# Feed-forward values kept in PSUM, its background work in set slots, and a new order of the same operations in the mixer

## The chip, the cores and the metric

The kernel runs on one core of one Trainium2 chip. The time is the device time of that core in microseconds (us), from its first to its last instruction and what lies around them. Engines are named as in the profile: PE is TensorE (PEld its weight loads), DVE is VectorE, ACT is ScalarE, POOL is GpSimd, SP is SyncE, which only issues DMAs here.

## The reference

A layer with two branches on the same normalised input, 8 sequences of 256 tokens, 256 features (2048 tokens in all):

```
xn = layernorm(x)
out = x + mixer(xn) + ffn(xn)

mixer: z, xbc, dt = split(xn @ W_in)         # 4096 | 4096 + 128 + 128 | 64 columns
       xbc = silu(causal_conv1d(xbc, 4 taps)) ; x, B, C = split(xbc)
       dt  = softplus(dt + bias)
       Y[i] = sum_{j<=i} (C_i . B_j) * exp(cs_i - cs_j) * dt_j * x_j      # per head, 64 heads of 64
       y = (Y + D*x) * silu(z) ; y = y * rsqrt(mean(y*y)) * norm_w ; out = y @ W_out

ffn, 6 times:  h = gelu(x @ W1.T + B1) ; x = h @ W2.T + B2 + x ; layernorm after each but the last
```

Everything is float32. Matrix products run as three products of two parts each: a value v is split in a high part (a copy in the type fp32r) and a low part (v minus the high part), and high x high, high x low and low x high are added up.

## The kernel before, in words

Three stages follow each other: `prepare` (layer norm, B, C, dt, and the first mixer tile's projections), `mlp` (the feed-forward) and `mix` (the mixer). Each engine has its own instruction list, written out in program order; engines meet only through semaphores. So an instruction that waits holds up all that stands behind it on its engine.

**Feed-forward.** 6 layers x 4 blocks of 512 tokens x 8 hidden tiles of 128 give 192 slots; `slots` calls each engine's `step(m, l, b, j)` for all of them. In slot m PE runs `second_product` (12 matmuls of 256 columns, L1405 to L1407, into four banks `p2`) of hidden tile m, and `first_product` (6 matmuls of 512 columns, L511, into two banks `p1`) of hidden tile m+8. ACT runs `hidden_tile` of m+8: gelu from PSUM to the SBUF tile `h` (L1432), then the high part (L1436). DVE runs `h_lo` of m+8: the low part (L1521), both operands in SBUF. When a block's eight slots are over, DVE adds the residual (`sums`, L1533), takes moments, POOL gives the inverse deviation (L1303), DVE normalises (L1551), PE transposes in slot 3 (L1391, two banks `p3`), DVE scales into the SBUF tile `xf` (`x_full`, L1563), ACT and DVE make its high and low parts (L1444, L1571). PE may overwrite `p2` only when `sums` has read it, and `p1` when the gelu of two tiles earlier is done. ACT also splits the next layer's weights, POOL takes their low parts and forms the residual rows.

**Background in the feed-forward.** For each of the mixer's 32 tiles, five slots apart from slot 8 on (`background(m)`: phases 0 to 4), one of the mixer's four token blocks gets its decay unit here: DVE computes exponents (`exponents`, L1593, 8 `tensor_scalar` instructions from SBUF to SBUF), ACT takes two exponentials of 768 columns (`decays`, L1478, between two table loads, since gelu has another table), POOL multiplies by the matrix C.B (`times_g`, L1325), SP stores to `dec_units`. Projection and output weights are split too (`split_w`, `split_o`, `split_low`), through one buffer for each half, and stored.

**Mixer.** 32 tiles of 128 channels (2 heads). `steps` calls `step(c)`; in a step each engine works on tiles c-1, c and c+1. Per tile: PE projects x and z (`project_x`, `project_z`, 4 blocks each, L511); ACT does tap 0 of the convolution (`conv0`, L869), DVE the other three (`taps`, L527), ACT the silu's (L878, L887); PE transposes x (`tokens`, L773), ACT copies it out (`copy_tokens`, L928); DVE makes exponents for three blocks (L1004, with `floor` in PSUM as a tensor operand), ACT the exponentials (`decays`, L897 to L907), POOL the product with C.B (`times_g`, L705), and PE uses it in `outputs(c, b, s)` (L795; block 3 comes by DMA from the background's units); DVE adds D*x and gates (L1019, L1032); ACT squares and takes the high part (`square`, `high`), POOL adds the squares and takes the low part (`add_square` L713, `low` L695); PE multiplies by W_out (`output_rows`, L813 to L815) two tiles later, DVE adds up (`add_rows`, L1048). SP loads next rows of cumulated sums (`srow`) once the decays of the tile before have read them.

## Time and profile before

| | us |
|---|---|
| median of 2 runs | 1858.68 (1858.42 to 1858.95) |
| profiled execution | 1856.85 |
| its span, first to last instruction | 1855.1 |
| `prepare` | 0 to 76.72 |
| `mlp` | 76.72 to 877.05 |
| `mix` | 877.05 to 1855.1 |
| granted TensorE clock, mean | 0.915 of 2.4 GHz |
| busy: PE, DVE, ACT, POOL | 1535, 1297, 1200, 1115 |

How to read it: an engine's busy time is the time in which at least one of its instructions ran; "idle before" is time in which it had none, put down to the engine whose signal ended it. The two long stages repeat a pattern, so the question in each is how long a repetition takes and which engine waits in it. PE's clock falls to half when it has stood still for some time, so a PE wait costs more than its own length. The same profile shows a matmul of 512 columns start every 0.23 us at the full clock and every 0.43 us at the half.

### The profile page before, as it was taken

How to read it: one execution, taken by the hardware profiler on the slowest of the kernel's cores; microseconds unless marked ns; L12 is line 12 of the kernel's file. 1: busy time of each engine (PE TensorE's matmuls, PEld its weight loads, DVE VectorE, ACT ScalarE, POOL GpSimd, SP SyncE). 2: the span in 40 equal slices, each digit the busy share in tenths (PEclk: the TensorE clock that was granted, in tenths of full speed). 3: DMA queues.
4: the chain of work that ended last, by engine and by line, in shares of the span. 5: the costliest groups of instructions: out<-in, count | busy, mean ns of one | idle time of the engine just before them, and what ended most of it. 6: DMA issues, size and time to landing. Idle time of an engine off the chain costs nothing.

```text
span 1855.1 us, 27400 instructions
## 1 busy us (share of the span) xinstructions
PE 1535.0 (83%) x9432; PEld 1277.2 (69%) x9432; DVE 1296.9 (70%) x2364; ACT 1200.2 (65%) x2004; POOL 1114.6 (60%) x753
## 2 busy tenths in 40 slices
PE   6697877697786887678789889898988989898896
PEld 4586766686775776667567767676766767676775
DVE  7667766776877777652777777767777776777764
ACT  6556646557665566543667677686767768686771
POOL 4255545555655656540567676777767677676765
PEclk9898888889898898889889999999999999999998
DMA  3353434344443443333523242333424242342422
GB/s 134 133 146 101 138 135 119 127 143 147 140 148 108 145 153 117 123 125 104 162 82 126 75 137 73 127 99 112 120 80 137 83 130 87 113 125 87 137 85 87
DMA packets 116154, 220.18 MB, mean 119 GB/s; under 512 B 20080, under 2 KB 36720, under 8 KB 114160
## 3 DMA queue, kind: packets, MB, share of 16 engines
q1 hardware_dynamic: 116016, 218.44, 37.4%
q8 instruction: 75, 1.23, 0.3%
q14 instruction: 63, 0.52, 0.1%
HBM read 157.57 MB, written 60.82 MB: 118 GB/s over the span
## 4 chain that ended last, share of the span: by engine, by line
PE 22%; POOL 19%; issue 7%; ACT 3%; DVE 1%; DMA 0%; POOLq 0%; SPq 0%; ACTq 0%; DVEq 0%
PE mix_pab L511 16%; POOL mix_dec L705 15%; PE mix_py L795 4%; POOL mix_glo L695 2%; POOL mix_sqacc L713 2%; PE mix_pt L773 1%; ACT mix_dec L904 1%; ACT mix_dec L907 1%; PE mix_pt L823 0%; DMA mix_wlo<-w_split 0%; DVE mix_acc L1064 0%; ACT mix_dec L897 0%; POOLq L544 0%; ACT mix_xtok L928 0%; DVE mix_xt L527 0%
## 5 line engine op out<-in xcount | busy, mean ns | idle before, releaser
L705 POOL TENSOR_TENSOR mix_dec<-mix_dec,gmat 128x768 f32<-128x768 f32 x192 | 349.5, 1836 | 83.3 <-ACT mix_dec L897 52.0
L1521 DVE TENSOR_TENSOR mlp_hlo<-mlp_h,mlp_hhi 128x512 fp32r<-128x512 f32 x192 | 190.6, 1000 | 241.8 <-ACT mlp_hhi L1436 225.6
L1405 PE MATMUL mlp_p<-mlp_w2hi,mlp_hhi 128*128 128x256 f32 x768 | 233.3, 304 | 100.7 <-DVE mlp_u L1533 88.8
L795 PE MATMUL mix_py<-mix_dec,mix_xtok 128*64 128x256 f32 (+1 forms) x2048 | 207.8, 341 | 94.5 <-POOL mix_dec L705 92.8
L695 POOL TENSOR_TENSOR mix_glo<-mix_yg,mix_ghi 128x512 fp32r<-128x512 f32 x128 | 164.7, 1287 | 184.3 <-ACT mix_ghi L938 184.3
L1432 ACT ACTIVATE mlp_h<-mlp_p,mlp_b1c 128x512 f32<-128x512 f32 x192 | 131.7, 686 | 177.8 <-PE mlp_p L511 143.7
L795 PEld LDWEIGHTS mix_py<-mix_dec,mix_xtok 128*64 128x64 f32 x2048 | 129.4, 139 | 167.0 <-POOL mix_dec L705 100.1
L1004 DVE SCALAR_TENSOR_TENSOR mix_dec<-mix_srow,tokpar,mix_floor 128x128 f32<-128x128 f32 (+1 forms) x768 | 238.7, 372 | 6.3 <-DMA mix_srow<-cs_rows 6.3
L1405 PEld LDWEIGHTS mlp_p<-mlp_w2hi,mlp_hhi 128*128 128x128 f32 x768 | 158.8, 207 | 117.0 <-issue 70.5
L1406 PE MATMUL mlp_p<-mlp_w2lo,mlp_hhi 128*128 128x256 f32 x768 | 229.3, 299 | 0.0
L1407 PE MATMUL mlp_p<-mlp_w2hi,mlp_hlo 128*128 128x256 f32 x768 | 229.2, 298 | 0.0
L511 PE MATMUL mix_pab<-xhi,mix_whi 128*128 128x512 f32 x496 | 219.1, 442 | 8.4 <-DMA mix_wlo<-w_split 5.8
L511 PE MATMUL mlp_p<-xhi,w1hi 128*128 128x512 f32 x384 | 165.8, 432 | 68.8 <-ACT mlp_h L1432 67.9
L511 PE MATMUL mix_pab<-xlo,mix_whi 128*128 128x512 f32 x496 | 207.0, 417 | 0.0
L511 PE MATMUL mix_pab<-xhi,mix_wlo 128*128 128x512 f32 x496 | 205.3, 414 | 0.0
L1593 DVE TENSOR_SCALAR mlp_unit<-mlp_srow,tokpar 128x256 f32<-128x256 f32 (+1 forms) x256 | 173.5, 738 | 6.8 <-DMA dec_units<-mlp_unit 6.8
L527 DVE SCALAR_TENSOR_TENSOR mix_xt<-mix_pab,mix_conv,mix_xt 128x1020 f32<-128x1020 f32 (+2 forms) x96 | 122.0, 1271 | 71.1 <-ACT mix_xt L869 69.3
L713 POOL TENSOR_TENSOR mix_sqacc<-mix_sqacc,mix_sq 128x512 f32<-128x512 f32 x124 | 157.7, 1283 | 21.9 <-ACT mix_sq L919 21.9
L1406 PEld LDWEIGHTS mlp_p<-mlp_w2lo,mlp_hhi 128*128 128x128 f32 x768 | 159.2, 207 | 7.3
L527 DVE SCALAR_TENSOR_TENSOR xt<-mix_pab,mix_conv,xt 128x1020 f32<-128x1020 f32 (+2 forms) x90 | 114.4, 1272 | 68.6 <-ACT xt L869 66.9
L511 PE MATMUL mlp_p<-xlo,w1hi 128*128 128x512 f32 x384 | 161.6, 421 | 0.0
L511 PE MATMUL mlp_p<-xhi,w1lo 128*128 128x512 f32 x384 | 161.6, 421 | 0.0
(145 smaller groups left out, 3904.0 us busy)
## 6 DMA issues: line engine op xcount, KB each, us to landing
mix_srow<-cs_rows SPq DMA_DIRECT2D x192, 256.0 KB, 4.8
dec_units<-mlp_unit SPq DMA_DIRECT2D x64, 384.0 KB, 2.3
mix_dec<-dec_units SPq DMA_DIRECT2D x32, 768.0 KB, 7.8
mlp_srow<-cs_rows SPq DMA_DIRECT2D x64, 256.0 KB, 4.8
mlp_wraw<-w_xz SPq DMA_DIRECT2D x31, 256.0 KB, 3.0
w_split<-mlp_bhi SPq DMA_DIRECT2D x31, 256.0 KB, 2.1
w_split<-mlp_blo SPq DMA_DIRECT2D x31, 256.0 KB, 2.5
mix_whi<-w_split SPq DMA_DIRECT2D x31, 256.0 KB, 4.7
```

Source lines behind the costliest of these rows:

```text
L511: last = pe.matmul(dst, w[:, k, :], x[:, k, cols], start=(i == 0), stop=(i == len(passes) - 1))
L527: return dve.scalar_tensor_tensor(d[:, :, k:SEQ], s[:, :, 0:SEQ - k], weight, d[:, :, k:SEQ], ALU.mult, ALU.add)
L695: pool.tensor_tensor(glo[:, t.par, cols(b)], yg[:, b, :], ghi[:, t.par, cols(b)].bitcast(F32), ALU.subtract).then_inc(glo_done, 1)
L705: pool.tensor_tensor(d, d, g, ALU.mult).then_inc(g_done, 1)
L713: pool.tensor_tensor(sqacc[:, cols(b)], sqacc[:, cols(b)], sq[:, b % 2, :], ALU.add).then_inc(sq_added, 1)
L795: last = pe.matmul(py[b % 2][hp, i], xtok[:, b % 2, 2 * s + j, hp], ring(c, b)[:, s, h, m], start=(j == 0), stop=(j == 1))
L1004: last = dve.scalar_tensor_tensor(ring(c, b)[:, s, h, k], srow[:, b, h, i], tokpar[:, tile, HPT * c + h:HPT * c + h + 1], floor[:, 0:1].br ...
L1405: pe.matmul(dst, hhi[:, j, k], w2hi[:, j, :], start=(j == 0), stop=False)
L1406: pe.matmul(dst, hhi[:, j, k], w2lo[:, j, :], start=False, stop=False)
L1407: last = pe.matmul(dst, hlo[:, j, k], w2hi[:, j, :], start=False, stop=(j == KH - 1))
L1521: dve.tensor_tensor(hlo[:, j, :], h[:, j % HB, :], hhi[:, j, :].bitcast(F32), ALU.subtract).then_inc(hlo_done, 1)
L1593: last = dve.tensor_scalar(unit[:, s, hd, seg], srow[:, k % 2, hd, i], tokpar[:, tile, HPT * k + hd:HPT * k + hd + 1], -CAP, ALU.subtract, ...
```

## The change

In the feed-forward:

- `h` and `xf` are gone. Gelu is written back in place to its PSUM bank, of which there are now four (`p1`, HB = 4); high and low parts are taken from there. PE may refill a bank when `h_lo` of four tiles earlier is done, not when a gelu is.
- The block's four sums share two banks (`p2`), the transposes have one bank (`p3`), used in slots 2 and 5, and `x_full` writes in place there. `floor` takes the eighth bank.
- DVE is two slots behind (LAG = 2): in slot m it takes the low part of tile m+6.
- Background exponents become `scalar_tensor_tensor` with the bound `floor` read from PSUM. The two exponentials of a tile become one of 1536 columns. Units and raw weights are double and triple buffered, and the low part of a weight is written over its raw value.
- The background's work stands in fixed slots of each layer: six tiles a layer (`UNIT_SLOTS`, `WEIGHT_SLOTS`), no longer every five slots.
- DVE no longer waits for the layer-norm columns before its first low part. The copy of xn to DRAM is made in eight pieces, block by block, not in two at the start.

In the mixer the four orders in `step` are rewritten; each engine has the same operations. SP issues the load of the D column after the units' load, not first.

```diff
+LAG = 2
+SPLITS = 3
+WEIGHT_SLOTS = {(0, 2): 0, (0, 6): 1, (1, 2): 2, (1, 6): 3, (2, 2): 4, (3, 2): 5}
+UNIT_SLOTS = {(0, 2): 0, (0, 4): 1, (1, 2): 2, (1, 4): 3, (2, 3): 4, (3, 3): 5}
...
-        p1 = [ps(f"p1{i}") for i in range(2)]
-        p2 = [ps(f"p2{i}") for i in range(4)]
-        p3 = [ps(f"p3{i}") for i in range(2)]
+        p1 = [ps(f"p1{i}") for i in range(HB)]
+        p2 = [ps(f"p2{i}") for i in range(2)]
+        p3 = ps("p3")
+        floor = ps("floor")
...
-                wait_past(pe, gelu_done, KH * n + j - 1)
+                wait_past(pe, hlo_done, KH * n + j - HB + 1)
...
-                act.activation(h[:, j % HB, :], p1[j % 2][:], ACT.Gelu,
+                act.activation(p1[j % HB][:], p1[j % HB][:], ACT.Gelu,
...
-                dve.tensor_tensor(hlo[:, j, :], h[:, j % HB, :], hhi[:, j, :].bitcast(F32),
+                dve.tensor_tensor(hlo[:, j, :], p1[j % HB][:], hhi[:, j, :].bitcast(F32),
...
-            def decays(k, s):
-                act.wait_ge(bg_arg_done, SPB * k + s + 1)
-                d = unit[:, s].rearrange("p h i -> p (h i)")
+            def decays(k):
+                act.wait_ge(bg_arg_done, SPB * (k + 1))
+                d = unit[:, k % 2].rearrange("p s h i -> p (s h i)")
                 act.activation(d, d, ACT.Exp, scale=-1.0).then_inc(bg_dec_done, 1)
...
-                        last = dve.tensor_scalar(
-                            unit[:, s, hd, seg], srow[:, k % 2, hd, i],
-                            tokpar[:, tile, HPT * k + hd:HPT * k + hd + 1], -CAP,
+                        last = dve.scalar_tensor_tensor(
+                            unit[:, k % 2, s, hd, seg], srow[:, k % 2, hd, i],
+                            tokpar[:, tile, HPT * k + hd:HPT * k + hd + 1],
+                            floor[:, 0:1].broadcast_to([P, seg.stop - seg.start]),
                             ALU.subtract, ALU.max)
...
             def step(m, l, b, j):
...
+                if older(l, b) and j == 0:
+                    x_lo(*older(l, b), 1)
+                if m + KH - LAG < NL * NB * KH:
+                    h_lo(m + KH - LAG)
                 if prior and j == 0:
+                    variances(*prior)
+                if prior and j == 1:
                     normalised(*prior)
-                if prior and j == 3:
-                    x_full(*prior)
+                if prior and j in (2, 5):
+                    x_full(*prior, (j - 2) // 3)
                 if prior and j == 4:
-                    x_lo(*prior)
+                    x_lo(*prior, 0)
```

Of the mixer's new `step` orders, in PE's, whose first five calls are on tile c-2 or c-3 and then `project_x(c - 1, 2)` and `project_x(c - 1, 3)`:

```diff
+                outputs(c - 2, 1, 0)
+                outputs(c - 2, 1, 1)
+                outputs(c - 2, 2, 0)
+                outputs(c - 2, 2, 1)
+                tokens(c - 2, 3)
+                project_z(c - 1, 0)
...
+                project_x(c, 0)
+                outputs(c - 2, 3, 0)
+                tokens(c - 1, 0)
+                project_x(c, 1)
...
+                output_rows(c - 1, 0)
+                output_rows(c - 1, 1)
```

The beginning of ACT's, and a piece from the middle of DVE's:

```diff
+                silu_z(c, 3)
+                square(c - 1, 0)
+                decays(c, 0, 1)
                 conv0(c + 1, 0)
                 conv0(c + 1, 1)
...
+                taps(c + 2, 0, 1)
...
+                add_rows(c + 1, 0)
+                taps(c + 2, 0, 2)
+                taps(c + 2, 0, 3)
+                add_dx(c, 3)
+                exponents(c + 2, 0, 0)
```

Where it moves instructions, first POOL in the mixer, one tile in the steady part. L705 (L709 after) is `times_g`, L695 (L699) `low`, L713 (L717) `add_square`. Before:

```order
L705 TENSOR_TENSOR mix_dec<-mix_dec,gmat 128x768 x4
L695 TENSOR_TENSOR mix_glo<-mix_yg,mix_ghi 128x512
L705 TENSOR_TENSOR mix_dec<-mix_dec,gmat 128x768
L713 TENSOR_TENSOR mix_sqacc<-mix_sqacc,mix_sq 128x512
L695 TENSOR_TENSOR mix_glo<-mix_yg,mix_ghi 128x512
L705 TENSOR_TENSOR mix_dec<-mix_dec,gmat 128x768
L713 TENSOR_TENSOR mix_sqacc<-mix_sqacc,mix_sq 128x512 x2
```

With the change:

```order
L709 TENSOR_TENSOR mix_dec<-mix_dec,gmat 128x768 x5
L699 TENSOR_TENSOR mix_glo<-mix_yg,mix_ghi 128x512
L717 TENSOR_TENSOR mix_sqacc<-mix_sqacc,mix_sq 128x512
L699 TENSOR_TENSOR mix_glo<-mix_yg,mix_ghi 128x512 x2
L709 TENSOR_TENSOR mix_dec<-mix_dec,gmat 128x768
L717 TENSOR_TENSOR mix_sqacc<-mix_sqacc,mix_sq 128x512 x2
```

The last product of a tile, for block 2, stood behind two low parts and a square of the tile before; now five products run together ahead of these, and the sixth is the first product of the next tile.

The second place is DVE in the feed-forward, where a block begins (`sums`, L1533 before, L1571 after; `h_lo` L1521 and L1559; `x_lo` L1571 and L1605; moments L1540, L1544, L1546 and L1578, L1582, L1584; normalising L1551 and L1589; `x_full` L1563 and L1598). Before:

```order
L1533 TENSOR_TENSOR mlp_u<-mlp_p,mlp_res 128x256 x4
L1521 TENSOR_TENSOR mlp_hlo<-mlp_h,mlp_hhi 128x512
L1540 BN_STATS mlp_stats<-mlp_u 128x6 x4
L1544 BN_AGGR mlp_mv<-mlp_stats 128x2 x4
L1546 TENSOR_SCALAR mlp_vare<-mlp_mv 128x4
L1521 TENSOR_TENSOR mlp_hlo<-mlp_h,mlp_hhi 128x512
L1551 TENSOR_SCALAR mlp_u<-mlp_u,mlp_mv,mlp_rstd 128x256 x4
L1521 TENSOR_TENSOR mlp_hlo<-mlp_h,mlp_hhi 128x512 x2
```

With the change:

```order
L1571 TENSOR_TENSOR mlp_u<-mlp_p,mlp_res 128x256 x4
L1605 TENSOR_TENSOR xlo<-mlp_p,xhi 128x512
L1559 TENSOR_TENSOR mlp_hlo<-mlp_p,mlp_hhi 128x512
L1578 BN_STATS mlp_stats<-mlp_u 128x6 x4
L1582 BN_AGGR mlp_mv<-mlp_stats 128x2 x4
L1584 TENSOR_SCALAR mlp_vare<-mlp_mv 128x4
L1559 TENSOR_TENSOR mlp_hlo<-mlp_p,mlp_hhi 128x512
L1589 TENSOR_SCALAR mlp_u<-mlp_u,mlp_mv,mlp_rstd 128x256 x4
L1559 TENSOR_TENSOR mlp_hlo<-mlp_p,mlp_hhi 128x512
L1598 TENSOR_SCALAR mlp_p<-mlp_p,mlp_gbc 128x512
```

The second half of the low part of x of two blocks ago (L1605) now stands between the sums and the low parts, the low parts are those of two slots earlier, and all of them read PSUM.

## Rows read from the trace of the kernel before

**Rows 1.** Stretches: length; PE, PEld, DVE, ACT, POOL busy; clock; DMA share; GB/s.

```profile
76.72:96.04 19.32, 13.94 (x49) 10.81 (x49) 4.52 (x6) 11.48 (x22) 5.01 (x7) 0.82 0.97 369
96.04:860.45 764.41, 601.16 (x3473) 531.98 (x3472) 529.63 (x871) 458.52 (x703) 411.59 (x267) 0.88 0.40 128
877.05:905.19 28.14, 17.74 (x92) 12.60 (x92) 16.77 (x35) 14.58 (x24) 10.95 (x8) 0.72 0.73 215
905.19:1794.31 889.12, 796.15 (x5233) 632.63 (x5234) 657.07 (x1267) 647.56 (x1140) 625.46 (x417) 0.96 0.35 106
1794.31:1855.10 60.79, 44.17 (x292) 37.84 (x291) 27.55 (x57) 20.80 (x39) 33.19 (x23) 0.84 0.28 91
```

**Rows 2.** PE in order of time: start, us; second_product's first matmul of two neighbouring slots.

```profile
98.86 0.28 PE L1405 MATMUL mlp_p<-mlp_w2hi,mlp_hhi 128*128 128x256 f32 x1
...
101.68 0.28 PE L1405 MATMUL mlp_p<-mlp_w2hi,mlp_hhi 128*128 128x256 f32 x1
```

**Rows 3.** The stretch 98 to 118, columns as in Rows 1.

```profile
98.00:118.00 20.00, 20.00 (x129) 18.05 (x128) 10.53 (x9) 9.65 (x16) 12.00 (x6) 1.00 0.79 175
```

**Rows 4.** Waits from 120 to 770: waiting, waited for, total us, times, longest.

```profile
DVE mlp_hlo L1521 <- ACT mlp_hhi L1436: 168.7, 67, 12.7
...
PE mlp_p L1405 <- DVE mlp_u L1533: 82.4, 18, 7.7
...
PE mlp_p L511 <- ACT mlp_h L1432: 62.3, 25, 11.3
```

**Rows 5.** Groups by line and shape, whole run: busy us, mean ns; idle before.

```profile
L1521 DVE TENSOR_TENSOR mlp_hlo<-mlp_h,mlp_hhi 128x512 fp32r<-128x512 f32 x192 | 190.6, 1000 | 241.8 <-ACT mlp_hhi L1436 225.6 <-DMA mlp_gbc<-ln_cols 15.9
...
L897 ACT ACTIVATE mix_dec<-mix_dec 128x768 f32<-128x768 f32 x96 | 80.5, 838 | 4.3 <-DVE mix_dec L1004 4.0
...
L527 DVE SCALAR_TENSOR_TENSOR mix_xt<-mix_pab,mix_conv,mix_xt 128x1020 f32<-128x1020 f32 x32 | 40.9, 1279 | 69.3 <-ACT mix_xt L869 69.3
...
L1391 PE MATMUL mlp_p<-ident,mlp_u 128*128 128x128 f32 x160 | 20.7, 272 | 0.0
...
L411 DVE TENSOR_TENSOR xlo<-prep_bank,xhi 128x512 fp32r<-128x512 f32 x8 | 5.1, 682 | 0.7 <-ACT xhi L346 0.7
```

**Rows 6.** The background's exponents on the page, both shapes together.

```profile
L1593 DVE TENSOR_SCALAR mlp_unit<-mlp_srow,tokpar 128x256 f32<-128x256 f32 (+1 forms) x256 | 173.5, 738 | 6.8 <-DMA dec_units<-mlp_unit 6.8
```

**Rows 7.** DVE in order of time: four exponents, twice; the mixer's eight with PSUM bound.

```profile
409.24 6.40 DVE L1593 TENSOR_SCALAR mlp_unit<-mlp_srow,tokpar 128x256 f32<-128x256 f32 x4
...
416.16 0.99 DVE L1593 TENSOR_SCALAR mlp_unit<-mlp_srow,tokpar 128x256 f32<-128x256 f32 x4
...
882.66 2.42 DVE L1004 SCALAR_TENSOR_TENSOR mix_dec<-mix_srow,tokpar,mix_floor 128x256 f32<-128x256 f32 x8 [5.48 <-DMA mix_srow<-cs_rows]
```

**Rows 8.** POOL in order of time, beside the first of these.

```profile
408.79 2.78 POOL L1312 TENSOR_TENSOR mlp_res<-mlp_u,mlp_grow 128x1024 f32<-128x1024 f32 x1 [1.92 <-DVE mlp_u L1551]
```

**Rows 9.** ACT in order of time: table load, and two neighbouring gelus.

```profile
421.33 1.28 ACT L1478 ACT_TABLE_LOAD   x1
...
425.51 0.69 ACT L1432 ACTIVATE mlp_h<-mlp_p,mlp_b1c 128x512 f32<-128x512 f32 x1
...
426.75 0.68 ACT L1432 ACTIVATE mlp_h<-mlp_p,mlp_b1c 128x512 f32<-128x512 f32 x1
```

**Rows 10.** PE in order of time, mixer: at full clock, and around its wait in the same tile.

```profile
1026.06 0.39 PE L511 MATMUL mix_pab<-xhi,mix_whi 128*128 128x512 f32 x1
...
1052.12 0.87 PE L795 MATMUL mix_py<-mix_dec,mix_xtok 128*64 128x256 f32 x8 [3.07 <-POOL mix_dec L705]
...
1054.20 0.63 PE L511 MATMUL mix_pab<-xlo,mix_whi 128*128 128x512 f32 x1
```

**Rows 11.** POOL in order of time, ahead of that wait's end.

```profile
1049.04 1.26 POOL L695 TENSOR_TENSOR mix_glo<-mix_yg,mix_ghi 128x512 fp32r<-128x512 f32 x1 [1.67 <-ACT mix_ghi L938]
1050.26 1.80 POOL L705 TENSOR_TENSOR mix_dec<-mix_dec,gmat 128x768 f32<-128x768 f32 x1
```

**Rows 12.** DMA issues by line: times, KB each, median us from issue to landing.

```profile
mix_srow<-cs_rows SPq DMA_DIRECT2D x192, 256.0 KB, 4.8
```

420 lines of the change are left out of this document (208 added, 212 removed).

## The prediction

> **What bounds the kernel now.** I read the busy time by stretch first [rows 1]. Two stretches hold 1653.5 of the span's 1855.1 us: 184 slots of the feed-forward in 764.41 us, 4.15 a slot, and 30 tiles of the mixer in 889.12, 29.64 a tile. In neither is an engine full. Per slot PE is busy 3.27, DVE 2.88, ACT 2.49, POOL 2.24; per tile 26.5, 21.9, 21.6 and 20.8. The mean clock is 0.88 and 0.96, so part of PE's busy time is run at 1.2 instead of 2.4 GHz. The time lies in waits, then, and in the clock that falls behind them.
>
> Next, what PE needs when nothing holds it. Two neighbouring slots at the start of the feed-forward are 2.82 us apart [rows 2]; in that stretch PE is busy 20.00 of 20.00 us at a clock of 1.00 [rows 3]. So 2.82 is PE's own length of a slot.
>
> Then who waits. In the feed-forward [rows 4] PE stood 82.4 us for DVE's sums, 18 times, 4.6 us each, and 62.3 us for gelu, while DVE stood 168.7 us for ACT's high parts. That is a ring, in which each engine arrives late by turns. DVE is the odd one: its low parts take 1000 ns on average where both operands lie in SBUF, against 682 for the same operation with one in PSUM [rows 5], and its background exponents sum to 173.5 us [rows 6]. Four of these took 6.40 us once and 0.99 another time [rows 7]; during the slow four POOL worked on SBUF too [rows 8]. The mixer's eight, whose bound lies in PSUM, took 2.42 [rows 7].
>
> In the mixer PE stops once a tile, 3.07 us for POOL's last product, and then runs matmuls of 0.63 instead of 0.39 us [rows 10]. POOL had the input of that product long before; it stood first for 1.67 us in front of a low part of the tile before and then worked on it [rows 11].
>
> **The change, part by part.** The sum is made against the profiled execution, 1856.85 us, which is 1.8 below the median of the runs shown, 1858.68.
>
> *Feed-forward, DVE.* 192 low parts go from 1.000 to 0.682 us, -61 us of DVE's work; the 40 low parts of x, by the same two rows, -13. Exponents go from 173.5 to 32 x 2.42 = 77, -96. DVE falls from 530 to about 360 us, 1.96 a slot. None of this is on the path by itself; its worth is that DVE reaches the sums in time.
>
> The pair of four slow and four fast exponents [rows 7] prices the choice of form: undisturbed, the old one would need 2 x 0.99 = 2.0 us a tile, less than 2.42. The Trainium skill, VectorE: DVE Perf Modes, section Why PSUM operands drop a tier, says that an operand in PSUM takes the fast two-port mode away from fp32; by that rule alone the new form costs 32 x 0.44 = 14 us more of DVE instead of 96 less. The trace agrees on the undisturbed four, but its mean over all 256 instructions, 738 ns [rows 6], is what the kernel pays.
>
> *Feed-forward, ACT.* One exponential of 1536 columns lies between 0.84 us (one row of 768) and 1.68 (two) [rows 5]; I take 1.5, as the elements stay. Table loads remain two a tile at 1.28 [rows 9]. Gelu into PSUM I leave at 0.69; no row has that destination, and a step of 0.1 either way is 19 us of ACT's work, under cover. A gelu and a high part take 1.24 [rows 9]. The heaviest block, a layer's first, has 8 x 1.24 + 4 x 1.28 + 2 x 1.5 and some six further passes of at most 0.62: 21.8 us, against PE's 8 x 2.82 + 1.04 of transposes [rows 5] = 23.6. ACT fits, barely. With four banks PE may be up to three slots, 8.5 us, ahead of DVE's low part, and one tile's lump on ACT (two loads and the exponential, 4.1 us) is shorter. With two banks it was not covered.
>
> *Feed-forward, PE.* Its instructions are the same. `sums` starts when the last second product ends and needs to free only one bank before PE is through with the first product of 1.4 us, so this wait should nearly go. What is late next is the chain through the moments, POOL and the normalising to the transposes, now in slot 2, and x_lo of the block before, in front of DVE's low parts. I charge 0.8 us for each of 23 blocks; the bounds are 0 and the 4.6 of today. So 184 x 2.82 = 519, transposes 20 x 1.04 = 21, waits 18: 558 instead of 764, **-206** (bounds -224 and about -118).
>
> *Feed-forward, start and queues.* DVE's first wait goes (15.9 us [rows 5]), but ACT's steps, each with a weight's high part, set this stretch; with four banks PE finishes its eight first products sooner: **-2** (0 to -5). On SP the same bytes go out, the copy of xn in eight pieces; the stores of units and weights stand past the loads of later tiles, with a second and third buffer behind them, and a row load of 4.8 us [rows 12] has a whole tile's distance. POOL issues the same products, behind ACT's one exponential rather than its first of two: half an exponential later, under a slot's slack. Both at nothing; if POOL's 2.24 a slot were no longer covered, each 0.1 would cost 18 us.
>
> *Mixer.* No work changes, only who stands behind whom. The product PE waited for now stands ahead of the low parts and squares, so 3.07 us of wait and the slow matmuls behind it go. PE's floor: 26.5 busy less what half clock costs. 0.96 on average means half clock for 8% of 29.64 us, 2.4 us, which lose 1.2: 25.3. If none of that loss were in the busy time, 26.5. I take 25.7: the floor and 0.4 for small waits; 30 x (29.64 - 25.7) = **-118** (bounds -130 and, if the wait only moves, 0). DVE, ACT and POOL with 22, 22 and 21 us lie beside it. The next late link is the first half of the taps. Between the end of project_x(c,1) and the start of project_x(c,2) PE has two output_rows at 1.4 (second product's length), three half outputs at about 0.75 (0.87 [rows 10] less the overlap), two transposes at 0.5: 6.0 us. In it must fit conv0 (at most the 0.84 of L897), three taps at 1.28 [rows 5], one add_rows (0.69, as L411) and the hand-overs: 5.4 and something. It fits with half a microsecond. Exponents of block 0 stand next, and their row load is issued only after decays(c,0,1).
>
> SP's D column moves behind the units' load; it is needed by add_dx only a tile later. Start and end of the mixer, 28.1 and 60.8 us [rows 1], I leave.
>
> Sum: 1856.85 - 206 - 2 - 118 = 1531.
>
> **Rivals.**
> *A, the mixer's links are too short.* ACT's conv0 stands behind a table load and a decay, the taps behind it, the exponents behind a DMA of 4.8 us. If one link is 1.8 us late per tile, a tile takes 27.5: 1531 + 54 = 1585. For it: half a microsecond of slack. Against: each of the three engines is under 22 us of 25.7.
> *B, banks held too long.* PE now waits for DVE's low part, not ACT's gelu. If in each block PE stands 3 us more, with 1.3 us of slow clock behind (as the mixer's 3.07 us cost about 1.2): 23 x 4.3 = 99, 1630. For it: ACT at 92% of the heaviest block. Against: it is heavy in two blocks of four.
> *C, POOL is not what slows DVE.* Then DVE keeps its 530 us, plus 14 by the undisturbed four, 2.96 a slot, more than PE's 2.93, and slots come to about 3.3: +68, 1599. The same section of VectorE: DVE Perf Modes in the Trainium skill would stand behind this. Against: 6.40 against 0.99 for the same four instructions.
> *D, slower than before.* DVE's x_lo stands in front of h_lo and waits for ACT's high part of x, which stands behind a gelu that waits for PE's first product, which waits for h_lo. Once ACT is more than three slots late this closes: first product, gelu, high part, low part and second product run one after another, 1.4 + 0.69 + 0.62 + 0.68 + 1.43 and hand-overs, 5.2 us a slot, 184 x 5.2 = 957: 1857 + 193 - 118 = 1932. It decides from 5.0 us a slot, where it eats the mixer's gain and 37 us more.
>
> **How the numbers follow.** Forecast 0.54, A 0.18, B 0.13, A and B together (1684) 0.05, C 0.05, D 0.02, and 0.03 that the stages keep their waits and the time stays within 2%. Two per cent, 37 us, is about what a measurement of this kernel can tell from no change. Predicted 1531. The forecast alone runs from 1500 (floor of PE everywhere: 224 + 5 + 130 off) to 1560. The range 1497 to 1620 holds it, A, C and part of B. Faster by over 2%: 0.95; within: 0.03; slower: 0.02.
>
> **What would show it.** Low parts of 0.68 us and exponents of 2.4 us a tile with no long ones; slots at 2.82 to 3.0 us; PE's wait for the sums under 1 us a block; a feed-forward of about 595 us. In the mixer a tile of 25.5 to 26, no PE wait on POOL, clock near 1.00 in both. The prediction is wrong if PE waits for DVE's low part in each block (B), if PE's wait turns up at project_x or at an output (A), or if low parts stay near 1000 ns (C).

## The result and the profile after

| | before | after |
|---|---|---|
| median of 2 runs, us | 1858.68 | 1495.31 (1493.44 to 1497.17) |
| profiled execution's span | 1855.1 | 1491.7 |
| mean granted clock, share of 2.4 GHz | 0.915 | 0.983 |

The ratio is 0.8045, with a 95% interval from 0.8002 to 0.8088: 363 us less. The forecast was 1531, and the range, 1497 to 1620, ends 1.7 us above the time. The direction held, and so did most of the mechanisms; the saving was forecast 37 us too small, and most of that lies in one term, the mixer's tile. All times here are of executions in one state; a fourth execution of e6_h_sbuf, 3925 us long at a granted clock of 0.36, is left out.

The page of the profile after: busy time by engine (share of the span, instructions), and the granted clock in 40 slices, in tenths:

```profile
PE 1412.4 (95%) x9432; PEld 1198.7 (80%) x9432; DVE 1151.7 (77%) x2365; ACT 1180.1 (79%) x1973; POOL 1074.5 (72%) x753
...
PEclk9799999999999999989999999999999999999997
```

PE is busy 95% of the span instead of 83%. The same view by stretch as [rows 1] (columns: stretch, its length, busy time and instructions of PE, PEld, DVE, ACT and POOL, granted clock, DMA share, GB/s):

```profile
0.00:92.61 92.61, 62.77 (x249) 49.46 (x250) 62.54 (x131) 56.56 (x96) 32.53 (x40) 0.89 0.39 125
92.61:646.02 553.41, 537.53 (x3455) 481.43 (x3454) 375.73 (x869) 435.64 (x670) 373.07 (x267) 1.00 0.56 181
646.02:690.90 44.88, 29.08 (x203) 24.55 (x201) 21.79 (x48) 17.33 (x28) 13.85 (x10) 0.85 0.63 205
690.90:1434.38 743.48, 739.29 (x5233) 605.23 (x5234) 661.74 (x1256) 648.21 (x1140) 618.68 (x413) 1.00 0.41 126
1434.38:1491.70 57.32, 43.77 (x296) 38.05 (x295) 29.93 (x64) 22.34 (x40) 36.35 (x26) 0.86 0.30 97
```

The stretches have the same ends as before, the start of the first second product, the end of the 184 slots, and the starts of the z projections of the mixer's tiles 1 and 31. Against [rows 1]:

| stretch | before | after | difference | forecast |
|---|---|---|---|---|
| to the first second product | 96.04 | 92.61 | -3.4 | -2 |
| 184 slots | 764.41 | 553.41 | -211.0 | -206 |
| end of feed-forward, mixer's start | 44.74 | 44.88 | +0.1 | 0 |
| 30 tiles | 889.12 | 743.48 | -145.6 | -118 |
| mixer's end | 60.79 | 57.32 | -3.5 | 0 |
| sum | 1855.1 | 1491.7 | -363.4 | -326 |

In both long stretches PE is now the bound: it is busy 537.5 of 553.4 us and 739.3 of 743.5, at a clock of 1.00 in both.

What PE still waits for, from 20 us to the mixer's start (the view of waits; total, times, longest):

```profile
PE mlp_p L1430 <- DVE mlp_u L1589: 14.7, 10, 1.8
...
PE mlp_p L514 <- DVE mlp_hlo L1559: 3.0, 1, 3.0
...
PE mlp_p L1444 <- DVE mlp_u L1571: 1.2, 5, 0.3
```

In the 30 tiles:

```profile
PE mix_pab L514 <- DVE mix_xt L530: 1.7, 1, 1.7
PE mix_pt L777 <- ACT mix_xt L882: 1.5, 1, 1.5
PE mix_pt L777 <- ACT mix_xtok L932: 1.4, 1, 1.4
```

Left out are `prepare`'s waits and 11.8 us for the split weights at the mixer's start. The 1.7 ends where the stretch begins, at 690.90, the other two by 713.60; with one more of 0.3 for taps they all lie in the first tile. The 82.4 us for the sums and the 62.3 for gelu of [rows 4] are 1.2 and nothing (the 3.0 for a bank come once, ahead of the first slot); what is late next are the normalised rows ahead of the transposes, as the prediction named them. In the mixer POOL isn't waited for any more, against once a tile in [rows 10].

DVE and ACT by form in the 184 slots (busy us, mean ns of one), the lines that answer to [rows 5, 6, 9]:

```profile
L1559 DVE TENSOR_TENSOR mlp_hlo<-mlp_p,mlp_hhi 128x512 fp32r<-128x512 f32 x185 | 125.6, 683 | 70.1 <-ACT mlp_hhi L1474 70.1
L1470 ACT ACTIVATE mlp_p<-mlp_p,mlp_b1c 128x512 f32<-128x512 f32 x184 | 122.2, 664 | 108.6 <-PE mlp_p L514 108.2
L1474 ACT CAST mlp_hhi<-mlp_p 128x512 fp32r<-128x512 f32 x184 | 108.1, 588 | 5.8
L1627 DVE SCALAR_TENSOR_TENSOR mlp_unit<-mlp_srow,tokpar,mlp_floor 128x256 f32<-128x256 f32 (+1 forms) x256 | 85.8, 407 | 0.0
L1515 ACT ACTIVATE mlp_unit<-mlp_unit 128x1536 f32<-128x1536 f32 x32 | 47.6, 1489 | 0.4
L1515 ACT ACT_TABLE_LOAD x32 | 41.1, 1283 | 0.6
```

And the spread of the first and the fourth line over the whole run (ns: least, median, most):

```profile
L1559 DVE TENSOR_TENSOR mlp_hlo<-mlp_p,mlp_hhi x192: 672/681/694, 84.6 to 650.4; 128x512 fp32r<-128x512 f32 x192
L1627 DVE SCALAR_TENSOR_TENSOR mlp_unit<-mlp_srow,tokpar,mlp_floor x256: 337/408/480, 97.5 to 596.9; 128x256 f32<-128x256 f32 x128
```

Low parts take 683 ns (forecast 682), the one exponential 1489 (forecast 1.5 us), the exponents 85.8 us in all, 2.68 a tile (forecast 77 and 2.42). No single low part took over 694 ns and no single exponent over 480.

### The profile page after: what moved, and what is told of

The parts are those of the page before. It is cut to its first block, busy times and chain, and to the rows that moved or that the text cites. A ratio compares the mean times of both kernels' runs of the same rounds, so it can differ in the third digit from the quotient of the medians.

```text
span 1491.7 us, 27124 instructions
## 1 busy us (share of the span) xinstructions
PE 1412.4 (95%) x9432; PEld 1198.7 (80%) x9432; DVE 1151.7 (77%) x2365; ACT 1180.1 (79%) x1973; POOL 1074.5 (72%) x753
## 4 chain that ended last, share of the span: by engine, by line
PE 51%; DVE 2%; ACT 1%; issue 1%; POOL 0%; DMA 0%; SPq 0%; POOLq 0%; DVEq 0%; ACTq 0%
PE mix_pab L514 23%; PE mix_py L799 11%; PE mix_pt L777 4%; PE mix_po L817 4%; PE mix_po L818 4%; PE mix_po L819 4%; DVE mix_xt L530 1%; DMA mix_srow<-cs_rows 0%; PE mix_pt L827 0%; DVE mix_dec L1008 0%; DVE xt L530 0%; POOL mix_dec L709 0%; DVE mix_acc L1068 0%; POOLq L547 0%; ACT xt L873 0%
## 5 line engine op out<-in xcount | busy, mean ns | idle before, releaser
L709 POOL TENSOR_TENSOR mix_dec<-mix_dec,gmat 128x768 f32<-128x768 f32 x192 | 353.0, 1855 | 131.3 <-ACT mix_dec L901 71.9
L1444 PE MATMUL mlp_p<-mlp_w2hi,mlp_hhi 128*128 128x256 f32 x768 | 219.3, 286 | 1.2 <-DVE mlp_u L1571 1.2
L514 PE MATMUL mix_pab<-xhi,mix_whi 128*128 128x512 f32 x496 | 204.7, 413 | 14.6 <-DMA mix_wlo<-w_split 11.8
L1470 ACT ACTIVATE mlp_p<-mlp_p,mlp_b1c 128x512 f32<-128x512 f32 x192 | 127.5, 664 | 111.7 <-PE mlp_p L514 111.3
L1559 DVE TENSOR_TENSOR mlp_hlo<-mlp_p,mlp_hhi 128x512 fp32r<-128x512 f32 x192 | 130.4, 683 | 81.9 <-ACT mlp_hhi L1474 81.9
L799 PE MATMUL mix_py<-mix_dec,mix_xtok 128*64 128x256 f32 (+1 forms) x2048 | 188.1, 331 | 3.4 <-ACT mix_xtok L932 2.7
L699 POOL TENSOR_TENSOR mix_glo<-mix_yg,mix_ghi 128x512 fp32r<-128x512 f32 x128 | 164.7, 1299 | 4.5 <-ACT mix_ghi L942 4.5
L717 POOL TENSOR_TENSOR mix_sqacc<-mix_sqacc,mix_sq 128x512 f32<-128x512 f32 x124 | 159.4, 1299 | 2.6 <-ACT mix_sq L923 2.6
L514 PE MATMUL mlp_p<-xhi,w1hi 128*128 128x512 f32 x384 | 152.3, 397 | 4.0 <-DVE mlp_hlo L1559 3.0
L1364 POOL TENSOR_TENSOR mlp_unit<-mlp_unit,gmat 128x768 f32<-128x768 f32 x64 | 117.7, 1846 | 52.5 <-ACT mlp_unit L1515 52.5
L1444 PEld LDWEIGHTS mlp_p<-mlp_w2hi,mlp_hhi 128*128 128x128 f32 x768 | 144.6, 188 | 9.7 <-POOL mlp_w2lo L1338 3.3
L817 PE MATMUL mix_po<-mix_ohi,mix_ghi 128*128 128x256 f32 x512 | 147.7, 288 | 3.1 <-DVE mix_acc L1052 3.0
L1445 PEld LDWEIGHTS mlp_p<-mlp_w2lo,mlp_hhi 128*128 128x128 f32 x768 | 144.8, 189 | 6.3
```

The costliest lines, as they stand in the source:

```text
L514: last = pe.matmul(dst, w[:, k, :], x[:, k, cols], start=(i == 0), stop=(i == len(passes) - 1))
L699: pool.tensor_tensor(glo[:, t.par, cols(b)], yg[:, b, :], ghi[:, t.par, cols(b)].bitcast(F32), ALU.subtract).then_inc(glo_done, 1)
L709: pool.tensor_tensor(d, d, g, ALU.mult).then_inc(g_done, 1)
L717: pool.tensor_tensor(sqacc[:, cols(b)], sqacc[:, cols(b)], sq[:, b % 2, :], ALU.add).then_inc(sq_added, 1)
L799: last = pe.matmul(py[b % 2][hp, i], xtok[:, b % 2, 2 * s + j, hp], ring(c, b)[:, s, h, m], start=(j == 0), stop=(j == 1))
L817: pe.matmul(dst, ghi[:, e, r], ohi[:, q % 2, e, :], start=(e == 0), stop=False)
```

## Experiments

All times are medians in us, with lowest and highest run, beside runs of the kernel before on the same chip. That kernel had medians of 1854.0 to 1859.8 us on the different chips, so differences between times from two chips are good to some 4 us.

**The two halves alone.** e1_mixer is the kernel before with the five new orders of the mixer; e2_ffn is the changed kernel with the old ones.

> The kernel before with the mixer of the changed kernel (its five orders), the feed-forward left as it was. Theory 1, the two stages' savings are separate: 30 tiles at 24.8 instead of 29.64 us and a tail 3.5 us shorter, 1859 - 145 - 3.5 = 1710 us, feed-forward stretch 764. Rival, the stages are coupled (the units and split weights that the feed-forward stores, or the clock it leaves): a tile of more than 25.2 us, total above 1722. The forecast's own price of the mixer, 25.7 a tile, would be 1741.

> The changed kernel with the mixer of the kernel before: the feed-forward part of the change alone. Theory 1, separate savings: 184 slots in about 553 us instead of 764, start 3.4 us shorter, mixer tile 29.6: 1859 - 211 - 3 = 1645 us. Rival, coupled stages: more than 8 us off that.

Measured: 1705.08 (1704.16 to 1706.88) and 1647.18 (1643.56 to 1647.56), with the kernel before at 1854.3. The halves save 149.2 and 207.1, together 356.3, where both at once save 363.4 (361.0 on another chip, r_after below). The 5 to 7 us between them are within two such differences. The stretches are sharper: in e1 30 tiles take 743.02 us (912.48 to 1655.50), in e2 the slots take 553.7 and the tiles 889.04. The lines are e2's:

```profile
92.30:646.00 553.70, 537.85 (x3456) 481.80 (x3455) 376.06 (x869) 436.98 (x673) 373.78 (x268) 1.00 0.56 182
694.51:1583.55 889.04, 796.08 (x5233) 632.74 (x5233) 657.00 (x1266) 647.65 (x1140) 625.18 (x417) 0.96 0.34 106
```

In e1 the feed-forward's last second products come about 1 us later than in the kernel before (872.7 against 871.6 us). So each long stage keeps its length whatever the other does, and the two can be studied apart.

**One edit on POOL.**

```diff
+                times_g(c, 2, 0)
+                times_g(c, 2, 1)
                 low(c - 1, 2)
-                times_g(c, 2, 0)
                 add_square(c - 1, 2)
                 low(c - 1, 3)
-                times_g(c, 2, 1)
                 add_square(c - 1, 3)
```

> The kernel before with one edit on POOL in the mixer: the last two products (times_g(c,2,0) and (c,2,1)) stand ahead of low(c-1,2) and add_square(c-1,2). Theory 1, that place in POOL's queue is the whole of PE's wait: the 3.0 us of wait a tile and the half clock behind it go, the tile falls to 24.8 to 25.4, the total to 1859 - 30 x 4.2 to 4.8 = 1715 to 1732. Rival, the wait passes to the next link of the old orders (ACT's high parts, DVE's exponents): the tile stays above 27, the total above 1780, and PE shows waits on ACT or DVE, or still on POOL's product with POOL itself waiting.

Measured: 1729.67 (1722.37 to 1732.89), ratio 0.9321 (0.9292 to 0.935). This edit gives 124.6 of the 149.2 us of all five orders. In 28 tiles PE is busy all but 1.75 us, and 711.11 / 28 = 25.40 a tile:

```profile
957.17:1670.03 712.86, 711.11 (x4931) 572.85 (x4930) 610.29 (x1177) 602.26 (x1064) 589.34 (x393) 1.00 0.40 124
```

The rival falls: no other link of the old orders was short. And the tile is 712.86 / 28 = 25.46 us, not 24.83.

**How long is a tile that nothing holds?** e4_light_pool takes e3 and cuts POOL's low parts and additions of squares to 8 columns of 512; the rest of both is left out.

> As e3_pool_order, and POOL's low parts and additions of squares in the mixer work on 8 columns of 512 (the other columns of the low parts are zero, and those of the squares' sum are left out). It asks how long a tile is that nothing holds in the old order of PE. Theory 1, the old order and the new one cost PE the same at full clock and the forecast only undersized what half clock took: 24.8 us. Rival 1, as forecast, the half clock took 1.2 us of 26.5: 25.3 us, and what the changed kernel has below that comes from PE's order (9 changes of kind a tile instead of 12). Rival 2, POOL is not the only link: above 26 us with PE waiting for ACT or DVE.

Measured: 1718.76 (1715.7 to 1721.81). The tile is the same as in e3, with POOL at 12.4 us instead of 21:

```profile
950.74:1663.62 712.88, 711.19 (x4931) 572.75 (x4930) 610.31 (x1177) 601.16 (x1064) 345.89 (x392) 1.00 0.40 124
```

So 25.46 is PE's own length in the old order, at full clock and unhindered. The changed kernel's 28 like tiles, 739.08 to 1434.38, take 695.30 us, 24.83 each, with PE busy 694.55. The same 176 matmuls (4931 and 4929 records in 28 tiles) are 0.63 us shorter in the changed kernel. Theory 1 and rival 2 fall. That rival 1 is right in its second half too, and PE's order is what gives the 0.63, isn't shown yet: the changed kernel has five new orders. (Counted as runs of one kind in the trace, the old order has 15 changes of kind a tile and the new one 12; the expectation says 12 and 9, which left out those at the transposes.)

**Is it the grouping?** Start-to-start times summed by kind over ten tiles of the timelines give, per tile, e4 against the changed kernel: output_rows 6.21 and 5.82, outputs 5.93 and 5.73, projections 11.58 and 11.53, transposes 1.73 and 1.75. That points at the groups: output_rows stand in four groups a tile in the old order and in two in the new, outputs in four and three. Two kernels should have shown it from the old side.

```diff
                 output_rows(c - 1, 0)
+                output_rows(c - 1, 1)
                 tokens(c - 1, 1)
-                output_rows(c - 1, 1)
                 tokens(c - 1, 2)
```

and `output_rows(c - 1, 3)` up behind `output_rows(c - 1, 2)`: e12_joined. e13_pe_groups also brings the outputs into three groups and keeps the transposes apart.

> e3_pool_order (the kernel before, two products ahead on POOL) with two lines moved in PE's mixer order: tokens(c-1,1) behind output_rows(c-1,1), output_rows(c-1,3) up to output_rows(c-1,2). PE changes from one kind of work to another 12 times a tile instead of 15, as in the changed kernel. Theory 1, a change of kind costs PE 0.2 us and nothing else separates 25.46 from 24.83: tile 24.8 to 24.9, total 1730 - 28 x 0.6 = 1710 to 1713 us. Rival, the 0.63 us lies elsewhere in the new order (waits, exponents earlier): tile 25.4, total 1729; or the moved rows wait for a low part or a copy, and the tile is longer.

> e3_pool_order (the kernel before, two products ahead on POOL) with PE's mixer order grouped as in the changed kernel: output_rows in two groups a tile instead of four, outputs in three instead of four, and no two token transposes next to each other. Theory 1, what separates 25.46 from 24.83 us a tile is that a broken group of output_rows or outputs costs PE about 0.2 us at its end: 25.46 - 2 x 0.2 - 0.2 = 24.85, total 1730 - 28 x 0.6 = 1713 us. Rival 1, the gain lies elsewhere in the new orders: 25.4, total 1728. Rival 2, the copies of the tokens now come late on ACT, whose order is the old one: waits of PE at tokens or outputs and a tile above 25.5.

Measured: 1748.49 (1744.38 to 1755.72) and 1794.4 (1791.11 to 1796.38), both slower than e3. Both ran into a wait. e12's tile is 26.14 us, of which 0.77 is this one (28 times):

```profile
PE mix_pt L773 <- ACT mix_xtok L928: 21.5, 28, 0.8
```

The transposes have one bank, so the second of two neighbouring `tokens` stands until ACT has copied the first. Without it e12 is at 25.37, only 0.09 below e3: its output_rows, in two groups instead of four, came down from 6.20 to 5.84, but its transposes went up by 0.4, since four of them followed by another four or by an output take 0.56 to 0.59 until the next start, followed by output_rows or a projection 0.35 to 0.42. e13's tile is 27.58, with 1.77 of waits:

```profile
PE mix_pt L773 <- ACT mix_xtok L928: 26.8, 29, 0.9
PE mix_pab L511 <- ACT zt L887: 12.2, 15, 0.8
PE mix_pab L511 <- ACT mix_zt L887: 11.4, 14, 0.8
```

PE's busy time in e13 is 743.21 / 29 = 25.63 a tile, more than e3's 25.40, although its groups are fewer. A matmul that stands last before a wait shows its full length, where its end is otherwise covered by the next: 24 output_rows ahead of a wait for a copy take 3.11 us to their end here, 2.88 in e12 without one, and six projections ahead of a wait 1.64 instead of about 1.40. So e13 can't be read as a test of grouping, and e12's whole tile can't either; only the part of its output_rows can. As kernels they say something else: neither regrouping of PE could be had with ACT's old order.

e15_split puts the question from the other side, in the changed kernel, where ACT, DVE and POOL keep their new orders: PE's groups are broken up again.

```diff
-                tokens(c - 2, 1)
                 outputs(c - 3, 3, 1)
...
                 output_rows(c - 2, 2)
-                output_rows(c - 2, 3)
                 outputs(c - 2, 1, 0)
                 outputs(c - 2, 1, 1)
+                output_rows(c - 2, 3)
...
                 output_rows(c - 1, 0)
+                tokens(c - 1, 1)
                 output_rows(c - 1, 1)
```

> The changed kernel with PE's mixer order broken up again as in the kernel before, all other engines left: output_rows in four groups a tile instead of two, outputs in four instead of three, 15 changes of kind of work instead of 12. The other engines' orders have 2 to 3 us a tile of slack here, so that this is the test of PE's grouping that e12 and e13 were not. Theory 1, each group broken costs PE about 0.2 us: tile 24.83 + 3 x 0.2 = 25.4, as in e3 and e4, total 1495.5 + 18 = 1513 us, PE without waits. Rival 1, grouping is worth nothing: 24.8, 1495 us. Rival 2, the moved rows wait for a low part or hold a bank: PE shows waits, and the tile is above 25.7.

Measured: 1538.83 (1538.42 to 1540.66), above each theory's total, because waits came as well. 26 tiles:

```profile
794.06:1476.50 682.44, 659.17 (x4579) 531.39 (x4578) 576.53 (x1094) 561.87 (x988) 546.92 (x365) 1.00 0.40 121
```

A tile is 26.25 us, of which 0.89 idle, for ACT's `silu_x` and `copy_tokens`, in every second tile each:

```profile
PE mix_pt L777 <- ACT mix_xt L882: 16.3, 13, 1.3
PE mix_pt L777 <- ACT mix_xtok L932: 6.4, 13, 0.5
```

PE is busy 659.17 / 26 = 25.35 us a tile at a clock of 1.00, against 24.81 in the changed kernel. Theory 1 had 25.4 for the tile; rival 2's waits came on top. The timeline of PE shows a broken group (start, duration):

```profile
1015.52 0.63 PE L777 MATMUL mix_pt<-ident,mix_xt 128*128 128x128 f32 x4
1015.90 0.36 PE L817 MATMUL mix_po<-mix_ohi,mix_ghi 128*128 128x256 f32 x1
1016.10 0.28 PE L818 MATMUL mix_po<-mix_olo,mix_ghi 128*128 128x256 f32 x1
1016.22 0.28 PE L819 MATMUL mix_po<-mix_ohi,mix_glo 128*128 128x256 f32 x1
...
1017.29 0.28 PE L819 MATMUL mix_po<-mix_ohi,mix_glo 128*128 128x256 f32 x1
1017.50 2.17 PE L799 MATMUL mix_py<-mix_dec,mix_xtok 128*64 128x256 f32 x24
```

Inside, a matmul starts every 0.12 us; the first, behind a transpose, and the last, ahead of an output, take 0.20 and 0.21 to the next start. In the changed kernel 24 of them stand together; the first, behind a projection, takes 0.12:

```profile
1005.89 0.28 PE L817 MATMUL mix_po<-mix_ohi,mix_ghi 128*128 128x256 f32 x1
1006.01 0.28 PE L818 MATMUL mix_po<-mix_olo,mix_ghi 128*128 128x256 f32 x1
...
1008.65 0.28 PE L819 MATMUL mix_po<-mix_ohi,mix_glo 128*128 128x256 f32 x1
1008.86 1.41 PE L799 MATMUL mix_py<-mix_dec,mix_xtok 128*64 128x256 f32 x14
```

24 take 2.97 us, the broken group of 12 takes 1.60. So a break costs 0.2 us or a little more, inside the busy time, where the view of waits can't show it. Start-to-start times by kind over ten tiles, us a tile, with the waits taken out:

| | e4 | e12 | changed kernel | e15 |
|---|---|---|---|---|
| output_rows | 6.21 | 5.84 | 5.82 | 6.35 |
| outputs | 5.93 | 5.81 | 5.73 | 5.88 |
| projections | 11.58 | 11.58 | 11.53 | 11.54 |
| transposes | 1.73 | 2.15 | 1.75 | 1.62 |

Of e15's 0.55 over the changed kernel output_rows give 0.53 for two more groups, outputs 0.15 for one more (0.05 of that are the ends of matmuls ahead of waits), and the transposes give 0.13 back, as one set of them now stands ahead of output_rows (0.38) instead of outputs (0.53). So PE's order alone is worth 0.5 us or more of the 0.63 a tile.

**What made DVE slow: POOL, or the form of the operands?** e5_exp_sbuf gives the background exponents their old form, e6_h_sbuf puts h back in SBUF, e14_quiet_pool takes e5 and cuts POOL's products and residual passes to 8 columns. e6 changes more than the place of h: h is a ring of three, where there are four banks, and raw and split weights have two buffers instead of three.

```diff
-                        last = dve.scalar_tensor_tensor(
+                        last = dve.tensor_scalar(
                             unit[:, k % 2, s, hd, seg], srow[:, k % 2, hd, i],
-                            tokpar[:, tile, HPT * k + hd:HPT * k + hd + 1],
-                            floor[:, 0:1].broadcast_to([P, seg.stop - seg.start]),
+                            tokpar[:, tile, HPT * k + hd:HPT * k + hd + 1], -CAP,
                             ALU.subtract, ALU.max)
```

```diff
-                act.activation(p1[j % HB][:], p1[j % HB][:], ACT.Gelu,
+                wait_past(act, hlo_done, m - HR + 1)
+                act.activation(h[:, m % HR, :], p1[j % HB][:], ACT.Gelu,
```

> The changed kernel with the feed-forward's background exponents in their old form (tensor_scalar, everything in SBUF, the bound an immediate). Theory 1, POOL's work on SBUF slows DVE's passes that have all operands there: mean well above the 407 ns of now, up to the 738 of before, so DVE +0 to +85 us over the stage, 2.0 to 2.5 a slot, still under PE's 2.8: total 1495 to 1512 us, with long ones (over 1 us) beside POOL. Rival (the forecast's C, the operand in PSUM is what costs): about 250 ns each, DVE 40 us less, total 1490 to 1497.

> The changed kernel with gelu writing SBUF again (a ring of three, paid for with two buffers instead of three for weights and split weights), the bank of the first product freed at the same point as now. Theory 1: low parts back from 683 to about 1000 ns (DVE +60 us, 2.4 a slot), gelu 664 to 686 and high parts 588 to 620 ns (ACT +10 us), and little of it on the path: 1495 to 1515 us. Rival: the low part's duration hangs on the rest of the order, not on where h lies: under 800 ns, total 1495.

> e5_exp_sbuf (exponents in SBUF) with POOL's work in the feed-forward cut: its products for the background units and its two residual passes work on 8 columns, and the exponents' bound is 0, which leaves most of the units and of the residual sums out. POOL falls from 373 us to about 170 in this stage; DVE's and ACT's work stays. Theory 1, POOL's passes are what makes an exponent of 0.27 to 0.34 us last up to 2.5: the mean of 811 ns falls with POOL's work, to 450 to 600. Rival, the long ones come from something else (DVE's own order, DMAs into SBUF, ACT): the mean stays above 700.

Measured: e5 1516.98 (1516.38 to 1518.63), e6 1524.10 (1524.06 to 1526.83), e14 1491.14 (1490.54 to 1491.73). The exponents in e5 (ns: least, median, most; then busy us and mean ns):

```profile
L1627 DVE TENSOR_SCALAR mlp_unit<-mlp_srow,tokpar x256: 273/345/2499, 98.3 to 622.6; 128x256 f32<-128x256 f32 x128
L1627 DVE TENSOR_SCALAR mlp_unit<-mlp_srow,tokpar 128x256 f32<-128x256 f32 (+1 forms) x256 | 189.8, 811 | 0.0
```

In e14:

```profile
L1627 DVE TENSOR_SCALAR mlp_unit<-mlp_srow,tokpar 128x256 f32<-128x256 f32 (+1 forms) x256 | 84.1, 399 | 0.0
```

And e6's low parts:

```profile
L1562 DVE TENSOR_TENSOR mlp_hlo<-mlp_h,mlp_hhi x192: 673/694/2883, 85.2 to 680.1; 128x512 fp32r<-128x512 f32 x192
L1562 DVE TENSOR_TENSOR mlp_hlo<-mlp_h,mlp_hhi 128x512 fp32r<-128x512 f32 x192 | 207.2, 1089 | 65.0 <-ACT mlp_hhi L1477 64.9
```

In e5 the mean is 811 ns, worse than the 738 of before [rows 6], though the median is 345. With POOL's work in the slots cut from 373 to 187 us the mean is 399. POOL is the cause, and most of all its long products and residual passes: the expectation, by share of POOL's time, was 450 to 600. Half of e6's low parts are nearly as quick as those from PSUM, 694 ns or less against 681; their mean is 1089. No run quiets POOL beside them, but the timelines of DVE and POOL agree: of the low parts listed one by one there, 53 are longer than 0.8 us, and all 53 ran beside a POOL instruction; in the changed kernel 141 ran beside one, and none took over 0.69. A long one ends about half a microsecond behind POOL's pass. Here POOL's 1.29 us end at 352.77, and DVE's low part, begun beside it, ends 0.54 us later:

```profile
351.52 1.79 DVE L1562 TENSOR_TENSOR mlp_hlo<-mlp_h,mlp_hhi 128x512 fp32r<-128x512 f32 x1
```

```profile
351.48 1.29 POOL L1360 TENSOR_TENSOR mlp_wraw<-mlp_wraw,mlp_bhi 128x512 fp32r<-128x512 f32 x1 [1.81 <-ACT mlp_bhi L1502]
```

The Trainium skill, SBUF — State Buffer, section Who interferes with whom, says that a DVE instruction with two SBUF inputs contends with a GpSimd instruction that reads SBUF. By the same section of the Trainium skill a DVE instruction in a two-port mode, which `tensor_scalar` can enter, contends with GpSimd too, and whoever issues first holds the shared ports for its whole instruction. And one with at most one SBUF input outside these modes doesn't contend, by that section of the Trainium skill. The traces agree on all three kinds: low parts from SBUF up to 2883 ns, `tensor_scalar` up to 2499, and with an operand in PSUM 694 and 480 at most.

The price of the old form undisturbed is also here: e14's quickest groups of eight exponents take 1.91 us, against 2.68 for the new form. (POOL isn't silent in e14: the mean of its 32 groups is 2.63, the longest 9.53.) So the rule that the prediction set against the change, in the Trainium skill, VectorE: DVE Perf Modes, section Why PSUM operands drop a tier, holds here with 1.91 against 2.68; contention, up to 9 us for eight exponents in e5, is the larger.

What it costs the kernel: e5 +21 us and e6 +28 over the changed kernel's 1495.8, both above the ends of their expectations (1512 and 1515), though DVE has room, 464.5 and 431.5 us of 547. So it isn't DVE's sum; PE waits where single instructions are late. In e5 PE stood 13.0 us for low parts and 10.5 for sums; in e6 26.9 at the transposes (14.7 in the changed kernel), and the stage's clock fell to 0.97. How much of e6's 28 us belongs to its smaller ring and buffers isn't shown.

**Banks, lag, exponentials, slots.** Four single edits of the changed kernel: `LAG = 1`; `HB = 2`; two exponentials of 768 columns; units in the slots (0,3), (1,3), (2,2), (2,4), (3,2), (3,4).

> The changed kernel with VectorE's low parts one slot behind instead of two (LAG = 1). Theory 1: with four banks and early sums the lag is a reserve only: +0 to +10 us, PE's wait at the transposes somewhat longer. Rival: the lag is what frees the sums; without it PE's wait for them comes back with some 3 us a block, 23 x 3 plus slow clock, +70 to +100 us, 1565 to 1595.

> The changed kernel with two banks for the first product instead of four (HB = 2). Theory 1: a bank's round is 1.4 + 0.66 + 0.59 + 0.68 and hand-overs, some 3.6 us of the 5.6 that two slots give; 2.0 us of reserve don't cover a tile's lump on ACT (4.1 us), so PE waits about 2 to 3 us for each of 32 tiles, with half clock behind: +80 to +130 us, 1575 to 1625. Rival: the banks don't matter once DVE is quick, +0 to +10 us.

> The changed kernel with two exponentials of 768 columns a tile instead of one of 1536. Theory 1: 2 x 0.84 instead of 1.49 us, ACT +6 us over the stage, all of it under cover, total 1493 to 1498 us. Rival, ACT is near its limit in a layer's first block and the banks don't cover it: +0.19 x 32 = 6 us or more on the path, 1501 and up.

> The changed kernel with the background units moved to the blocks in which ACT also makes the weights' high parts: one, one, two and two a layer's block instead of two, two, one and one. ACT's sum in the third and fourth block is then 8 x 1.25 + 8 x 0.41 + 2 x 4.06 + 2 x 0.59 and up to 2.3 of split weights, 23 to 25 us against PE's 23.5. Theory 1, ACT now sets these blocks and the ring shows it: 10 blocks x 1 to 2 us, +10 to +25 us. Rival, four banks smooth it over the layer, whose sum hasn't changed: +0 to +5 us.

Measured: 1557.24 (1555.97 to 1559.62), 1578.59 (1577.67 to 1579.71), 1502.54 (1501.29 to 1505.58) and 1527.4 (1524.69 to 1528.52). PE's largest wait in the slots, first e7:

```profile
PE mlp_p L1444 <- DVE mlp_u L1571: 50.0, 20, 3.6
```

e9:

```profile
PE mlp_p L514 <- DVE mlp_hlo L1559: 58.9, 61, 2.7
```

e8:

```profile
PE mlp_p L1430 <- DVE mlp_u L1590: 16.6, 10, 1.9
```

e10:

```profile
PE mlp_p L1430 <- DVE mlp_u L1589: 31.7, 10, 3.5
```

The lag is worth 61 us: without the second slot DVE stands 206.5 us for ACT's high parts, with the sums behind, and PE's wait for the sums comes back, 20 times 2.5 us. My theory 1 falls, the rival's mechanism is the right one, a little smaller than its 70 to 100. The banks are worth 83 us, inside theory 1's 80 to 130, but in 61 waits of 1 us and not in 32 of 2 to 3. Two exponentials cost some 7 us, of which 3 are their own time (50.6 us busy against 47.6): the rival's number, 1501 and up. PE's waits at the transposes grew by only 2 of these 7, and where the rest lies isn't shown. Units in ACT's full blocks cost 32, above theory 1's 25; 17 of them are longer waits at the transposes (31.7 against 14.7), with a clock of 0.97 in the stage instead of 1.00. So ACT had little free room: each edit has its price although the stage's sum of work is nearly unchanged.

**The wait that was left.** e11_later moves the transposes, x_full, x_hi and the first x_lo one slot down:

```diff
-                if j in (2, 5) and before(l, b):
-                    transposes(*before(l, b), (j - 2) // 3)
+                if j in (3, 6) and before(l, b):
+                    transposes(*before(l, b), (j - 3) // 3)
...
-                if j in (3, 6) and before(l, b):
-                    x_hi(*before(l, b), (j - 3) // 3)
+                if j in (4, 7) and before(l, b):
+                    x_hi(*before(l, b), (j - 4) // 3)
```

> The changed kernel with the feed-forward's transposes, x_full, x_hi and the first x_lo one slot later (3 and 6 instead of 2 and 5, and so on). Theory 1, the 14.7 us for which PE stands ahead of the transposes are 20 normalisings that end 0.7 us late, and a slot of 2.8 us covers them: 1495 - 15 to 1495 - 12, 1480 to 1483 us. Rival, the chain's end (x_hi in slot 7, the second x_lo) is then late for the next layer or takes ACT's place ahead of a gelu: 1495 or more.

> The changed kernel once more, beside e11 on the same chip. As before, 1495 us within 3.

> The changed kernel with transposes and what follows them one slot later, beside the changed kernel on the same chip. Theory, the 14.7 us of wait at the transposes go and nothing comes in its place: 13 to 16 us less than the changed kernel. Rival, the 14.5 us between the two runs so far are partly the difference between chips: less than 8.

Measured: 1480.82 (1478.76 to 1482.9), and beside the changed kernel on one chip 1482.62 (1478.59 to 1483.26) against its 1495.76 (1494.35 to 1496.63); ratios to before 0.7981 (0.796 to 0.8003) and 0.8061 (0.8041 to 0.8081). 13.1 us less, at the lower end of the expected 13 to 16: the waits at the transposes (10 of 1.5 us, not the 20 of 0.7 of the expectation) are gone from the trace and nothing stands in their place. PE is busy 545.8 us of 547 from 93 to 640, against 531.1 in the changed kernel:

```profile
93.00:640.00 547.00, 545.82 (x3522) 490.02 (x3521) 367.84 (x875) 440.06 (x676) 373.17 (x267) 1.00 0.58 185
```

This version beats both kernels.

## Why the prediction was right or wrong

- **What bounds the kernel: right.** Nothing was full, the time lay in waits and in the clock behind them. With the waits gone PE is busy 95%, and its clock is 1.00 in both stages.
- **DVE's work: right in kind and size.** Low parts 0.683 (0.682 forecast). Exponents 2.68 us a tile (2.42), so DVE had 376 us, not 360, 2.04 a slot. The reason given, POOL beside it, is shown by e14 for the exponents and by the timelines of e6 for the low parts, and rival C is refuted: its low parts would have stayed at 1.00. (Its price was also reckoned wrong: 184 x 3.3 = 607 us is 49 above the sum's 558, not 68.)
- **ACT: right.** Exponential 1.49 (1.5), two table loads, gelu 0.664 and high part 0.588, both a little quicker than with h in SBUF (0.686 and 0.620 before; e6 0.687 and 0.621). "ACT fits, barely" is borne out by e8 and e10: 3 us more work, or a second unit in a full block, already lengthen the kernel.
- **Feed-forward, PE: right.** (553.4 - 14.7 - 1.2 - 21) / 184 = 2.81 a slot, 2.82 forecast; waits 15.9 us against 18, at the transposes, as named. -211 came, -206 was forecast. That DVE's extra slot was needed for it (e7, 61 us) the prediction hadn't priced: its reasoning on the waits names only the banks, and taking them back alone (e9) costs 83 of the 211.
- **Start: -3.4 for -2**, inside its bounds.
- **Mixer, the wait: right.** The 3.07 us a tile were the place of two products in POOL's queue; e3 takes them away alone. Rival A didn't come: PE waited for taps twice, 1.7 and 0.3 us, in the first tile, and no link was late tile after tile.
- **Mixer, the floor: this step failed.** "No work changes, only who stands behind whom" and, from it, "PE's floor: 26.5 busy less what half clock costs", 25.3, taken as 25.7. The half clock was sized well: busy time fell from 26.54 to 25.40 in e3, 1.14 against 1.2. Two things were not. The 0.4 for small waits, 12 us in 30 tiles, became 4.2 us (743.48 less 739.29 busy): 7.8. And I read the floor from PE's old order, while the change rewrites that order too: 30 x 25.3 = 759 us of busy time became 739.3, 19.7 less. With fewer broken groups the same matmuls need 24.83 us a tile, not 25.46 (e3 and e4 against the changed kernel), and e15 gives 0.54 of that back by PE's order alone. So the bound of -130, and with it the range's low end, was no bound.
- **Mixer's end, left at 60.8: 57.3.** The tile's gain probably goes on in the last tiles. The prediction put this at nothing, though the same orders run there. That the 3.5 us have the same cause isn't shown by itself.

Together the mixer gave 27.6 + 3.5 us more than forecast and the feed-forward 5.0 + 1.4, less 0.1 between them: 37.4, the whole difference of 363.4 and 326. Of rivals A, B and D no trace of the changed kernel shows a sign; B's mechanism, banks held too long, is what e9 brings about.
